# A masked attention and sparse sum, regrouped into rounds of one row tile

**Profiler page.** One profiled execution on the slowest core, in us unless ns is written; L12 is line 12 of the kernel. 1 busy time (PEld: TensorE's weight loads), 2 busy tenths in 40 slices (PEclk: granted clock), 3 DMA queues, 4 the chain that ended last, 5 costly groups with the idle time before them and its releaser, 6 DMA issues. The chain is left out here.

```text
span 2010.3 us, 38830 instructions
## 1 busy us (share of the span) xinstructions
PE 1778.3 (88%) x13118; PEld 1668.0 (83%) x13118; DVE 1413.0 (70%) x2651; ACT 1095.4 (54%) x1821; POOL 574.2 (29%) x363
## 2 busy tenths in 40 slices
PE   7899798999992947999999989999996788599997
PEld 4797698999992925899999979999994578599997
DVE  5564665788886665999999975555554399656664
ACT  2333333888881324677777755666663244357674
POOL 0110310444531000233323103444420065035552
PEclk9899897999996969899999978999997799699999
DMA  1220224577522301000000042435112111424432
GB/s 56 87 90 0 87 72 160 148 233 245 151 31 71 130 31 48 18 16 30 15 29 16 13 179 80 151 107 151 25 17 53 49 64 52 157 80 128 128 80 47
DMA packets 54523, 167.26 MB, mean 83 GB/s; under 512 B 7296, under 2 KB 34304, under 8 KB 46944
## 3 DMA queue, kind: packets, MB, share of 16 engines
q1 hardware_dynamic: 30416, 134.94, 19.1%
q0 software_dynamic: 18240, 24.92, 7.1%
q10 hardware_dynamic: 5776, 6.24, 0.9%
HBM read 144.18 MB, written 23.28 MB: 83 GB/s over the span
## 5 line engine op out<-in xcount | busy, mean ns | idle before, releaser
L1723 PE MATMUL mix_pup<-mix_rows_t,mix_up 128*128 128x128 f32 x4432 | 512.4, 276 | 2.8 <-ACT mix_rows_t L1785 2.8
L1723 PEld LDWEIGHTS mix_pup<-mix_rows_t,mix_up 128*128 128x128 f32 x4432 | 504.7, 192 | 4.2 <-ACT mix_rows_t L1785 4.2
L2037 DVE TENSOR_TENSOR mix_down<-mix_w_down,mix_down 128x2048 fp32r<-128x2048 f32 (+1 forms) x95 | 202.3, 2129 | 161.5 <-ACT mix_down L1820 160.3
L2107 POOL DMA_INDIRECT slot_out<-mix_y,mix_ids x95 | 155.7, 1639 | 403.1 <-ACT mix_y L1794 272.3
L2098 POOL DMA_INDIRECT mix_rows<-slot_rows,mix_ids x95 | 206.3, 2171 | 225.4 <-DVE mix_ids L1964 178.2
L77 PE MATMUL mix_pout<-mix_down,mix_h_t 128*128 128x256 f32 x702 | 206.1, 294 | 2.7 <-ACT mix_y L1794 1.5
L79 PE MATMUL mix_pout<-mix_down,mix_h_t 128*128 128x256 f32 x702 | 198.3, 282 | 0.0
L78 PE MATMUL mix_pout<-mix_down,mix_h_t 128*128 128x256 f32 x702 | 198.2, 282 | 0.0
L1151 ACT CAST heads_att_t<-heads_turned 128x512 fp32r<-128x512 f32 (+1 forms) x352 | 132.4, 461 | 108.3 <-PE heads_turned L1094 108.2
L1640 ACT COPY mix_up<-mix_w_up 128x1800 f32 (+2 forms) x95 | 160.4, 1688 | 29.4 <-issue 28.4
L1820 ACT CAST mix_down<-mix_w_down 128x2048 fp32r (+1 forms) x95 | 167.4, 1763 | 11.6 <-PE mix_pout L79 10.8
(11 more groups left out here) (349 smaller groups left out, 3846.6 us busy)
## 6 DMA issues: line engine op xcount, KB each, us to landing
mix_w_down<-in_w_down SPq DMA_DIRECT2D x24, 1024.0 KB, 5.2
mix_w_up<-in_w_up SPq DMA_DIRECT2D x16, 1028.0 KB
mix_w_up<-in_w_up SPq DMA_DIRECT2D x8, 2048.0 KB, 7.6
att_adj<-in_adj_rows SPq DMA_DIRECT2D x22, 704.0 KB, 4.1
mix_w_up<-in_w_up SPq DMA_DIRECT2D x8, 1536.0 KB, 6.3
spread_adj<-in_adj_t SPq DMA_DIRECT2D x11, 704.0 KB, 4.1
heads_mask<-in_adj_rows SPq DMA_DIRECT2D x11, 704.0 KB, 4.1
gat_adj<-in_adj_t SPq DMA_DIRECT2D x11, 704.0 KB, 4.1
```

The costliest lines, as they stand in the source:

```text
L1723: ins = pe.matmul(pup[b][k][:, (m - m0) * P:(m - m0 + 1) * P], up[u][:, w:w + P], rows_t[u][:, c, :], start=(c == 0), stop=(c == DC - 1))
L2037: dve.tensor_tensor(low[:, :].unsqueeze(1), weights.down[:, bass.ds(own_side, 1), 0:KH * D], high[:, :].bitcast(F32).unsqueeze(1), ALU.sub ...
L2107: pool.indirect_dma_start(out=acc[:, :], out_offset=bass.IndirectOffsetOnAxis(ap=ids[:, j:j + 1], axis=0), in_=y[u][:, :], in_offset=None, ...
```

**Old kernel.**

| what | value |
|---|---|
| time, median of 3 runs | 2007.47 us (2005.85 to 2011.32) |
| the profiled execution's own time | 2012.09 us |
| its span | 2010.3 us |
| TensorE busy in the span | 1778.3 us (88%) |
| VectorE busy in the span | 1413.0 us (70%) |
| ScalarE busy in the span | 1095.4 us (54%) |
| last copy of the projection stage ends | 1577.43 us from the start of the span |
| end of the last masked sum, as VectorE takes it | 1717.43 us |
| granted TensorE clock, 1620 to 1670 us, of full speed | 1.00 |
| the same, 1730 to 1750 us | 0.50 |
| one pass over 128x1408, VectorE alone | 1.62 us |
| one pass over 128x1408, ScalarE | 1.35 to 1.38 us |

**Computes.**

```python
xn = layernorm(x)
type_sum_a = adj_a @ xn
type_sum_b = adj_b @ xn
attn_a = sigmoid(concatenate([type_sum_a, xn], 1) @ Wa.T + ba)
attn_b = sigmoid(concatenate([type_sum_b, xn], 1) @ Wb.T + bb)
h = xn @ W_sa
scores = (h @ a_sa[0, :Hd])[:, None] + (h @ a_sa[0, Hd:])[None, :]
e = where(adj_a != 0, exp(-leaky_relu(scores, 0.01)), 0.0)
x_a = (e / (sum(e, 1) + 1e-05)) @ h
x_b = adj_b @ (xn @ W_gcnb) + b_gcnb
x = x + sigmoid(attn_a * x_a + attn_b * x_b)
```

**Change tried.** GpSimd's work in the stage (the low part of the adjacency split, the bias) goes to VectorE. The score's addition goes from VectorE to ScalarE: 11 activations of 128x128 with the right score as bias. The right score is no longer made by 44 small products but in the projection stage, as a multiply-and-sum on VectorE for each row tile. Adjacency tiles 0 and 1 and the small operands are loaded during the projection stage. Gates, mixing, sigmoid (as a hyperbolic tangent) and the addition to x are done tile by tile, two and three rounds behind, and so are the row statistics, which the expert stage then takes as known. The small stage that wrote the columns at the ends of hg is gone; those writes stand at the head of the gate stage.

```diff
                     dve.wait_ge(part_high, i + 1)
+                    if right is not None:
+                        dve.tensor_tensor_reduce(out=unread[:, :], in0=prod[u][:, 0:D], in1=right_row[:, :], scale=1.0,
+                                                 scalar=0.0, op0=ALU.mult, op1=ALU.add, accum_out=right_sum[u][:, 0:1]) \
+                           .then_inc(right_done, 1)
+                        dve.wait_ge(right_done, 2 * i + 1)
+                        dve.sem_inc(right_begun, 1)
+                        dve.tensor_copy(right[:, bass.ds(i, 1)], right_sum[u][:, 0:1]).then_inc(right_done, 1)
...
+            if right is not None:
+                dve.wait_ge(col_in, 16)
+                dve.tensor_copy(right_wide[:, :, :], right_col[:, :, 0:1].to_broadcast([P, DC, P])).then_inc(col_wide, 1)
+                dve.wait_ge(row_made, 1)
+                dve.tensor_copy(right_row[:, :], ring[3][:, 0:D]).then_inc(col_wide, 1)
+                dve.wait_ge(col_wide, 2)
...
+            if right is not None:
+                pe.wait_ge(col_wide, 1)
+                for c in range(DC):
+                    ins = pe.matmul(ring[3][:, c * P:(c + 1) * P], right_wide[:, c, :], g.ident[:, :], start=True, stop=True)
+                ins.then_inc(row_made, 1)
...
+    def load(self, sp):
+        sp.dma_start(self.a_left[:, :, :], self.d["a_left"]).then_inc(self.loaded, 16)
+        self.load_adj(sp, 0, 0)
+        sp.dma_start(self.bias[:, 0:D], self.d["b_gcnb"].to_broadcast([P, D])).then_inc(self.loaded, 16)
+        sp.dma_start(self.bias[:, D:D + 2], self.d["b_gates"].to_broadcast([P, 2])).then_inc(self.loaded, 16)
+        self.load_adj(sp, 1, 1)
...
-            for k in range(NT):
-                for c in range(DC):
-                    ins = pe.matmul(pright[:, 2 * k:2 * k + 2], ht[:, c, k * P:(k + 1) * P], a_right[:, c, :],
-                                    start=(c == 0), stop=(c == DC - 1))
-            ins.then_inc(right_ready, 1)
...
-        @block.gpsimd
...
+            def split_adj(t):
                 i, s, u = t
                 act.wait_ge(adj_in[u], 16 * (s + 1))
                 act.wait_ge(xb_ready[u], s)
                 act.copy(adj_parts[u][0][:, :, :], adj[u][:, :, :]).then_inc(adj_high, 1)
...
+            def gates(t):
+                i, s, u = t
+                act.wait_ge(gate_asked, i + 1)
+                act.activation(gate[u][:, :], asked[u][:, :], ACT.Tanh, scale=0.5).then_inc(gate_done, 1)
+
+            def add_ends(t):
+                i, s, u = t
+                if not (isinstance(i, int) and i < 2):
+                    act.wait_ge(exp_done, i - 1)
+                own = left[:, bass.ts(i, P)]
+                for k in range(NT):
+                    ins = act.activation(z[u][:, k, :], own, ACT.Identity, bias=right[:, k:k + 1])
+                ins.then_inc(z_ready, 1)
+
+            def exponent(t):
+                i, s, u = t
+                act.wait_ge(z_bent, i + 1)
+                if not (isinstance(i, int) and i < 2):
+                    act.wait_ge(e_low, i - 1)
+                act.activation(e[u][:, :, :], z[u][:, :, :], ACT.Exp, scale=-1.0).then_inc(exp_done, 1)
+
+            def scale_own(t):
+                i, s, u = t
+                act.wait_ge(den_step, 4 * i + 4)
+                act.mul(mix[u][:, :], pa[u][:, 1:D + 1], own_part[u][:, 0:1]).then_inc(xa_used[u], 1)
+
+            def split_e(t):
+                i, s, u = t
                 act.wait_ge(e_masked[u], s + 1)
                 act.wait_ge(xa_ready[u], s)
                 act.copy(e_parts[u][0][:, :, :], e[u][:, :, :]).then_inc(e_high, 1)
...
+
+            def sigmoid(t):
+                i, s, u = t
+                act.wait_ge(mixed, i + 1)
+                act.activation(sig[u][:, :], mix[u][:, :], ACT.Tanh, scale=0.5).then_inc(sig_done, 1)
...
+            def body(t, prev):
+                old = two_before(t)
+                if prev is None:
+                    split_adj(t)
+                    for n in range(len(LEFT)):
+                        copy_left(n)
+                    act.wait_ge(left_copied, len(LEFT))
+                    add_ends(t)
+                exponent(t)
+                if old is not None:
+                    gates(old)
+                if not is_last(t):
+                    split_adj(following(t))
+                if prev is None:
+                    split_e(t)
+                if not is_last(t):
+                    add_ends(following(t))
+                if old is not None:
+                    scale_own(old)
+                if prev is not None:
+                    split_e(t)
+                if old is not None:
+                    sigmoid(old)
+
+            tiles(act, NT, body)
+            for t in ENDS:
+                gates(t)
+                scale_own(t)
+                sigmoid(t)
...
+            def split_adj(t):
+                i, s, u = t
+                dve.wait_ge(adj_high, i + 1)
+                high, low = adj_parts[u]
+                dve.tensor_tensor(low[:, :, :], adj[u][:, :, :], high[:, :, :].bitcast(F32), ALU.subtract) \
+                   .then_inc(adj_ready[u], 1)
+
+            def ask(t):
+                i, s, u = t
+                dve.wait_ge(xb_ready[u], s + 1)
+                dve.tensor_tensor(xb[u][:, :], pb[u][:, 0:WB], bias[:, :], ALU.add).then_inc(xb_used[u], 1)
+                dve.wait_ge(xb_used[u], s + 1)
+                dve.tensor_tensor(asked[u][:, :].unsqueeze(1), xb[u][:, D:WB].unsqueeze(1), ex[:, bass.ds(i, 1), 2:4],
+                                  ALU.add).then_inc(gate_asked, 1)
                 dve.wait_ge(xa_ready[u], s + 1)
...
+                dve.tensor_scalar(den[:, :], pa[u][:, 0:1], 1e-5, None, ALU.add).then_inc(den_step, 1)
+
+            def mask(t):
+                i, s, u = t
                 dve.wait_ge(exp_done, i + 1)
                 dve.scalar_tensor_tensor(e[u][:, :, :], adj[u][:, :, :], 0.0, e[u][:, :, :], ALU.not_equal, ALU.mult) \
                    .then_inc(e_masked[u], 1)
...
+
+            def join(t):
+                i, s, u = t
+                dve.wait_ge(gate_done, i + 1)
+                dve.tensor_scalar(gate[u][:, :], gate[u][:, :], 0.5, 0.5, ALU.mult, ALU.add).then_inc(den_step, 1)
+                dve.wait_ge(den_step, 4 * i + 2)
+                dve.reciprocal(inv[:, :], den[:, :]).then_inc(den_step, 1)
+                dve.wait_ge(den_step, 4 * i + 3)
+                dve.tensor_tensor(own_part[u][:, :], inv[:, :], gate[u][:, 0:1], ALU.mult).then_inc(den_step, 1)
+
+            def add_other(t):
+                i, s, u = t
+                dve.wait_ge(xa_used[u], s + 1)
+                dve.scalar_tensor_tensor(mix[u][:, :], xb[u][:, 0:D], gate[u][:, 1:2], mix[u][:, :], ALU.mult, ALU.add) \
+                   .then_inc(mixed, 1)
+
+            def bend(t):
+                i, s, u = t
+                dve.wait_ge(z_ready, i + 1)
+                dve.scalar_tensor_tensor(z[u][:, :, :], z[u][:, :, :], 0.01, z[u][:, :, :], ALU.mult, ALU.max) \
+                   .then_inc(z_bent, 1)
+
+            def split_e(t):
+                i, s, u = t
                 dve.wait_ge(e_high, i + 1)
                 high, low = e_parts[u]
...
+                dve.tensor_tensor(low[:, :, :], e[u][:, :, :], high[:, :, :].bitcast(F32), ALU.subtract).then_inc(e_low, 1)
+
+            def renew(t):
+                i, s, u = t
+                own = g.x[:, bass.ds(i, 1), :]
+                dve.wait_ge(sig_done, i + 1)
+                dve.scalar_tensor_tensor(own, sig[u][:, :].unsqueeze(1), 0.5, own, ALU.mult, ALU.add).then_inc(x_done, 1)
+                dve.wait_ge(x_done, 2 * i + 1)
+                dve.sem_inc(begun, 1)
+                dve.bn_stats(g.stats[:, i, :], g.x[:, i, :]).then_inc(x_done, 1)
+
+            def body(t, prev):
+                old = two_before(t)
+                if prev is None:
+                    split_adj(t)
+                    dve.tensor_scalar(g.x[:, :, :], g.x[:, :, :], 0.5, None, ALU.add).then_inc(halved, 1)
+                    dve.wait_ge(halved, 1)
+                    bend(t)
+                if old is not None:
+                    ask(old)
+                mask(t)
+                if old is not None:
+                    join(old)
+                if not is_last(t):
+                    split_adj(following(t))
+                if prev is None:
+                    split_e(t)
+                if three_before(t) is not None:
+                    renew(three_before(t))
+                if not is_last(t):
+                    bend(following(t))
+                if old is not None:
+                    add_other(old)
+                if prev is not None:
+                    split_e(t)
+
+            tiles(dve, NT, body)
+            renew((NT - 3, (NT - 3) // 2, (NT - 3) % 2))
+            for t in ENDS:
+                ask(t)
+                join(t)
+                add_other(t)
+                renew(t)
```

(166 more changed lines are left out.)

11 lines of the change are left out of this document (1 added, 10 removed).

**After the run.** Faster: a run takes 1.7% less time than it did.

The kernel went from 2007.69 us to 1975.53 us (medians of 4 runs each); the ratio is 0.9826 with a 95% interval of [0.9812, 0.9840]. The span of the profiled execution went from 2010.3 to 1974.9 us.

The account below looks back on a forecast made before the run. VectorE was taken to pace the rounds, close above TensorE. Head 13, rounds 16, tail 16 and a shorter TensorE pause 2, less 2 for row sums, gave about 45 us off 2007.69: 1963 us, range 1950 to 1977.

Parts of the forecast that it names:

- The addition is slow only beside GpSimd: Masked sum's rounds: the exponent's addition takes 1.62 us in the first round, 4.64 later, when GpSimd does its splits.
- A round of 8.9 us, paced by VectorE: Masked sum's rounds: four full VectorE passes of about 1.55 us plus small steps of about 2.7, close above TensorE.
- ScalarE, put at 7.4 us a round: Masked sum's rounds: ScalarE's work with the addition comes to about 7.4 us, so VectorE still paces.
- the estimate of 2.6: Masked sum's rounds: the addition in eleven pieces on ScalarE takes about 2.6 us.
- 16 us from the rounds: Gate stage: ten rounds of 8.9 us instead of 10.3 to 10.5; last sum ends near 1688, not 1717.4.
- 13 us from the head: Gate stage's start: early loads and split, no right part; first attention sum at 1596.5 instead of 1609.51 us.
- 16 us from the tail, of them 3.7 for statistics: After the last sum: gates, mixing, sigmoid and 3.69 us of statistics move into rounds, leaving about 4 us and a barrier.
- 2 us of cost for the row sums in the projection: Projection stage: the row sums placed there may cost 2 us.
- 2 us from a warmer TensorE in the expert stage: Expert stage: a shorter TensorE pause before it may return 2 us.
- The other side: Rounds: TensorE idles to half clock, 66 products take 16 us, 55 us lost, end near 2035; chance of slower 0.02.

**Why the prediction was right, and where its terms were off.**

The forecast was 1963 us, range 1950 to 1977; 1975.53 us was measured, inside but near the upper end. The direction and the mechanism were right: a gain from a shorter head (from the projection's last copy to the first masked sum), shorter rounds and a shorter tail (from the last masked sum to the expert stage), with VectorE pacing the rounds. Of the gain of 45 us that was worked out, 32 came; three terms were too large (the rounds, the statistics, TensorE's clock) and one cost too small (the row sums).

**Main cause.** The largest part of the gain that was measured alone is that GpSimd no longer holds up VectorE. With only GpSimd's two operations moved to VectorE, the kernel before fell by 12.0 us, from 2009.67 to 1997.68 us: the addition took 1.61 us instead of 4.64, the round 9.03 us instead of 10.53. With only the split given back to GpSimd, the changed kernel took 1983.59 us. Two further parts were taken out one at a time: without the loads ahead it took 1982.94 us (5.4 us of the gain), and with the tail after the last round 1982.67 us (5.5 us). These come to 23 of the 32 us. What the new order of the first splits and the addition on ScalarE are worth was not tried alone. In the rounds the addition's move pays little by itself: they took 91.16 us in the kernel before without GpSimd's operations, and 89.34 us in the changed kernel without the mixing steps (two kernels with different heads). It makes room on VectorE for the mixing steps, with which the rounds took 96.39 us.

The rows of the kernel before show how the two engines hold each other up:

```profile
1694.46 4.21 POOL L1332 TENSOR_TENSOR gat_adj_parts<-gat_adj,gat_adj_parts 128x1408 fp32r<-128x1408 f32 x1 [4.33 <-ACT gat_adj_parts L1360]
1695.52 4.62 DVE L1400 TENSOR_TENSOR gat_z<-gat_left,gat_right 128x1408 f32<-128x1408 f32 x1
...
1698.62 2.12 POOL L1325 TENSOR_TENSOR gat_xb<-gat_xb,gat_bias 128x256 f32<-128x256 f32 x1
1700.18 2.04 DVE L1403 SCALAR_TENSOR_TENSOR gat_z<-gat_z 128x1408 f32<-128x1408 f32 x1
```

GpSimd's split ends at 1698.67 us, and VectorE's addition 1.47 us later, about the length of one undisturbed pass. GpSimd's bias, which takes 0.65 to 0.74 us in the two rows at the end of the stage, begins at 1698.62 and ends 0.60 us after that addition; VectorE's next pass again ends 1.48 us after the bias.

- *The addition is slow only beside GpSimd.* Right, and shown from both sides. The Trainium skill, page "SBUF — State Buffer", section "Who interferes with whom", says that VectorE and GpSimd share a pair of ports as an exclusive lock, and that a VectorE operation with two inputs in SBUF (the memory the tiles lie in) contends with a GpSimd one that reads from it. The trace agrees: with the split on GpSimd a product of one column lasted 3.07 us instead of 0.16 and ended with GpSimd's pass of 3.23 us.
- *A round of 8.9 us, paced by VectorE.* Right: 9.03 us. With the mixing steps taken out of the rounds they fell to 8.10 us, and TensorE's 66 products then ran without a gap from 1640 to 1665 us. ScalarE, put at 7.4 us a round, was busy for 8.2 (18.09 us in the 20 from 1640 on), mostly because its eleven pieces took 3.33 us; the estimate of 2.6 had no row behind it.
- *16 us from the rounds.* Too much: 11.5. The step that failed is "ten rounds of 8.9 us": from the first masked sum to the last, 1600.04 to 1692.27 us, they took 9.22 us on average. The first took 12.31 us, the next eight 8.85 to 9.08, the last 8.04. In the first, two sets of ScalarE's eleven pieces (from 1598.21 and 1605.77 us) stand in the chain between the splits at 1598.36 and 1610.67 us. That they took 3.33 us instead of 2.6 explains about 1.5 of the 3.4 us beyond 8.9; the rest is that chain itself, in which VectorE waits for ScalarE, and was not separated further. The sum also had a slip: 1596.5 us, ten rounds of 8.9 and a last sum of 4.2 us (1692.27 to 1696.43) make 1689.7 and not 1688, so 1.7 of the 16 us were never in it.
- *13 us from the head.* Right: 14.4 us from the projection's last copy on. The first masked sum still began at 1600.04 us and not 1596.5, because the projection ended 4.9 us later than before. With the loads late the head was 8.2 us longer, with the right score as products 4.5 us longer.
- *16 us from the tail, of them 3.7 for statistics.* The tail was right, its statistics not: the stretch from the last sum to the expert stage shrank by 13.1 us, but with the statistics taken again in the expert stage the kernel took 1977.50 us, 31.8 us below the kernel before instead of 32.2, and the logits' chain of 21.74 us stands either way. The step that failed took the end of the statistics for the point where the expert stage goes on.
- *2 us of cost for the row sums in the projection.* Too little: about 3.5 us. In the profile of the change the projection got 6.1 us longer, but in other kernels with the same row sums it took 47.8 to 48.1 us instead of 50.60; at a granted clock of 1.00 from 1544 us on it took 44.23 us without and 47.76 us with them, and the difference stands already at its last split (34.53 and 38.07 us after the first statistics pass). The other 2.6 us are TensorE's clock, a term that the sum did not have. With the row sums taken out the projection took 44.30 us; but the products that replace them cost 4.5 us in the head, and the kernel took 1975.21 us. This part of the change is worth nothing measurable.
- *2 us from a warmer TensorE in the expert stage.* It did not come: the granted clock is 0.50 from 1700 to 1720 us, the lower of its two levels (1.2 GHz), as it was from 1730 to 1750 us before, though TensorE's pause ahead of the stage fell from 17.43 to 4.28 us.

The other side, a TensorE that idles into the half clock in the rounds, occurred only at the start: the granted clock is 0.50 from 1600 to 1604 us, in the first masked sum, after the wait of 7.82 us, and 1.00 from 1610 to 1700 us.

**What to carry to other kernels.**

Where a VectorE pass has several lengths in the trace, look which engine was running during the long ones before giving the work to somebody else: here moving GpSimd's work onto the busiest engine made that engine's round 1.5 us shorter. Work that leaves a tail for the rounds costs there what it takes on the pacing engine: 13.1 us gained at the end were worth about 6, because the rounds grew by 7.1. And before a term is counted for work that disappears, follow the chain behind it; a pass beside a longer chain is worth nothing.

**What the runs showed of the hardware.**

- The hold-up did not depend on the size of VectorE's operation: with the split on GpSimd a product of one number per partition lost 2.9 us, in the kernel before an addition of 1408 numbers per partition lost 3.0. A one-input reciprocal that overlapped the start of GpSimd's pass took its usual 0.16 us. GpSimd waits as well: its split takes 3.16 us in the first tile, where VectorE is idle, and 4.0 us on average.
- Eleven ScalarE passes of 128x128 take 3.33 us, one of 128x1408 takes 1.36 us: pieces cost 2.4 times the whole.
- TensorE's granted clock differed between kernels where the work is the same. After its pause of 2.53 us ahead of the projection's last products it fell to 0.50 in the changed kernel, and stayed at 1.00 in that with the split on GpSimd, whose projection is the same; the views by windows (PE, weight load, VectorE, ScalarE, GpSimd busy; clock; DMA), first of the changed kernel, then of the other:

```profile
1568.00:1572.00 4.00, 1.47 (x7) 1.25 (x6) 2.29 (x7) 0.65 (x2) 0.00 (x0) 0.78 0.00 0
1572.00:1576.00 4.00, 4.00 (x11) 3.06 (x10) 0.00 (x0) 0.59 (x1) 0.00 (x0) 0.50 0.00 0
```

```profile
1568.00:1572.00 4.00, 1.47 (x7) 0.90 (x6) 2.76 (x10) 0.65 (x2) 0.00 (x0) 1.00 0.00 0
1572.00:1576.00 4.00, 4.00 (x20) 3.44 (x19) 0.69 (x1) 0.76 (x2) 0.00 (x0) 1.00 0.00 0
```

The projection took 50.60 us in the one and 47.76 us in the other, so up to 2.8 us of a difference in one profile can be the clock's. With the tail after the last round the projection took 50.64 us, with the loads late 48.00.
